# A state space scanned with four states to a step's partitions, weighted sums computed turned, and PSUM banks given out by tables

## The chip, the cores and the metric

The kernel runs on one core of a Trainium2 chip. The metric is the device time of one execution in microseconds, as the median over runs; the profiled execution has a span of its own, which stands beside it in the table below. The engines are TensorE (PE in the rows, PEld its weight loads), VectorE (DVE), ScalarE (ACT), GpSimd (POOL) and SyncE (SP), which here only issues transfers.

## The reference

The input is 16 sequences of 256 tokens with 128 channels. One state-space block is followed by two layers of local attention and a gated feed-forward network; both parts end in a residual and a layer norm.

```
# state space: 256 inner channels, 16 states, over 256 tokens
u     = silu(conv4(x @ in_w + in_b))
delta = softplus((u @ dt1_w + dt1_b) @ dt2_w + dt2_b)
A_bar = exp(delta * A)                          # per channel, token and state
h_t   = A_bar_t * h_(t-1) + (A_bar_t - 1) / A * B * u_t
y     = sum_n C_n * h_n + D * u
x     = layernorm(x + (y * silu(x @ gate_w + gate_b)) @ out_w + out_b)
# two layers: 8 heads of 64, windows of 64 tokens (each looks at itself and the one before)
q, k  = rotary(l2norm(q) * qs, l2norm(k) * ks)
o     = softmax(mask(q k^T * 8)) v
x     = x + o @ wo
x     = x + (a * gelu(g)) @ w2 + b2             # hidden width 341
out   = layernorm(x_in + x)
```

The decay rates A do not depend on the channel. Both kernels compute the scan in differences of u, each step being `(state + du) * decay`, and fold the weights B, C and 1 / A into the matrices with which the states are summed.

## The kernel before

**Tiles and groups.** The sequences go in ten groups of 1, 1, 2, 2, 2, 2, 2, 2, 1, 1 sequences (`SIZES`, L33). The state space runs group by group (`step g`), the attention by tiles of 128 tokens (64 of them over both layers, `TILE`), the feed-forward network by (layer, group), 20 of them (`QUAD`).

**Order.** Every engine executes a list of named steps that is written out in the file (`PE_ORDER`, `ACT_ORDER`, `DVE_ORDER`, `POOL_ORDER`, `SP_ORDER`; `run`, L655); the function of a step waits on semaphores for its inputs and for the buffers it overwrites. An engine works strictly in the order of its list, so a step that waits holds up all that stand behind it.

**State space of a group.** TensorE projects u and the gate (`u_in`, `gate_in`); VectorE convolves (`conv0`, `conv1`); ScalarE applies silu; TensorE computes `rank` and `step_in`; ScalarE computes softplus; VectorE adds up delta (`step_size`, L1041) and the differences of u (`differences`, into `du`). Then there are 16 scan steps, one for each state. Step n has 128 channels on its partitions and, in its columns, two channel halves of each sequence of the group with 257 columns each: 1028 columns for two sequences, 514 for one. ScalarE computes `decay` of the step (L859, a ring of three), VectorE scans (L1062, a ring of three results), and TensorE adds the step's result into the banks YY by `state_y` (L1339): four matmuls of 64 by 64 weights (`diag`, one diagonal block per state, built by GpSimd), two halves of partitions by two channel halves. `skip` (L1331) starts the sum with D u, and `gated`, `mamba_out` and a layer norm end it.

**Attention of a tile.** `qk_in` (bank pair AA) gives q and k; ScalarE squares them (L877), VectorE sums (`sums`, L1119) and multiplies by the rotary tables (`rope`, L1136, L1137), GpSimd computes the norms (`scale`, L764, L768) and adds and scales (`rotate`, L773, L777). `qk_T` transposes into BB, ScalarE copies; `scores` go to BB, VectorE takes `row_max` (L1157), ScalarE the exponentials (`softmax`, L914, into `prob`, of which there is one copy), VectorE the reciprocal of the sums (`inverse`, L1143). `probs_T` transposes the unscaled exponentials, ScalarE copies them to `probT`; `weighted` multiplies them by v (16 matmuls into bank C), VectorE scales the result by the reciprocal (`attended`, L1150, into `o_s`), TensorE transposes it (`out_T`, four matmuls, L1457, into C), ScalarE copies it to `oT` (L924), and `attn_out` multiplies by wo. `v_even`, a copy of v shifted by half a tile, is made by transfers on SP's queue (L715, L716).

**Banks.** `HOLDS` says which of the PSUM banks a step fills: AA takes `qk_in` and two chunks of `up_gate`; BB takes `qk_T`, `scores` and `probs_T` (YY does for odd tiles of the last group); C takes `v_in`, `weighted`, `out_T`; M takes everything else, all three chunks of `up_a` among it. `free` (L1258) waits until the step that last held the bank has been read out.

## Time and profile before

| what | us |
| --- | --- |
| median of 3 runs | 1068.75 |
| their range | 1062.86 to 1068.75 |
| span of the profiled execution | 1068.3 |
| TensorE busy in it | 929.2 |
| VectorE busy | 872.8 |
| ScalarE busy | 786.6 |
| GpSimd busy | 695.8 |

The trace comes from one profiled execution. A row of the instruction groups names the line, the engine, the operation, out<-in with their shapes, the number of instructions, their busy time, the mean of one in ns, and the idle time that the engine spent ahead of them with what ended it. A row of waits reads: this engine at this line waited for that engine at that line, us in total, times, longest. A row of a timeline gives the start, the busy time, the instruction and their number; idle time before it stands in brackets. A window's row gives the busy time of each engine in a stretch, the number of instructions in brackets, and the granted clock of TensorE as a share of full speed.

### The profile page before, as it was taken

Reading aid. Unit: us, or ns where it says so; the run is one execution under the profiler, and the core shown is the slowest. Engines: PE = TensorE matmul, PEld = TensorE weight load, DVE = VectorE, ACT = ScalarE, POOL = GpSimd, SP = SyncE. Lnnn points to the kernel's source line nnn. Section 1 sums busy time; section 2 is a strip of 40 time slices with the busy share of each in tenths; the row PEclk is TensorE's granted clock in tenths of the full one; section 3 lists DMA queues with packets and bytes.
Section 4 is the critical chain, followed back from the end, with each engine's and each line's share of the span. In section 5 each row is a group of like instructions: output and inputs, shape, how many; then the busy total and the mean of one; then the engine's idle time right before and its main releaser. Section 6 shows DMA issues by size and latency. Waiting matters only on the chain. (4 is left out here: it accounts for less than half of the span.)

```text
span 1068.3 us, 25986 instructions
## 1 busy us (share of the span) xinstructions
PE 929.2 (87%) x10152; PEld 560.7 (52%) x10152; DVE 872.8 (82%) x1244; ACT 786.6 (74%) x1897; POOL 695.8 (65%) x386
## 2 busy tenths in 40 slices
PE   5577698899889989999999989998989999987875
PEld 2223345446455565556564646465655666664463
DVE  6788987998889986999999988998898976754542
ACT  5448666886898859886999688877869877783740
POOL 3026615787588775898688859884866677763731
PEclk9788889899999989999999999999999999999986
DMA  7000100010000100000101100100000100110010
GB/s 229 11 6 10 26 1 6 17 33 9 16 16 22 38 20 25 22 24 4 35 12 26 27 13 14 31 21 17 17 22 20 27 6 17 26 27 1 21 31 11
DMA packets 22618, 25.63 MB, mean 24 GB/s; under 512 B 2869, under 2 KB 14815, under 8 KB 22495
## 3 DMA queue, kind: packets, MB, share of 16 engines
q1 hardware_dynamic: 22207, 23.81, 8.6%
q8 instruction: 81, 1.33, 0.5%
q14 instruction: 42, 0.34, 0.1%
q10 hardware_dynamic: 288, 0.14, 0.0%
HBM read 9.26 MB, written 2.10 MB: 11 GB/s over the span
## 5 line engine op out<-in xcount | busy, mean ns | idle before, releaser
L1062 DVE TENSOR_TENSOR_SCAN scan<-du,decay 128x1028 f32<-128x1028 f32 (+1 forms) x160 | 306.3, 1952 | 10.9 <-PE YY L1252 7.3
L768 POOL TENSOR_TENSOR rn<-ssc,expo 128x16 f32<-128x16 f32 x64 | 214.0, 3344 | 5.3
L764 POOL TENSOR_SCALAR ssc<-ss 128x16 f32<-128x16 f32 x64 | 62.4, 975 | 213.4 <-DVE ss L1119 212.8
L914 ACT ACTIVATE prob<-BB,nmax 128x128 f32<-128x128 f32 x472 | 165.7, 380 | 39.4 <-DVE nmax L1157 28.0
L859 ACT ACTIVATE decay<-delta,negA 128x1024 f32<-128x1024 f32 (+1 forms) x160 | 154.2, 986 | 18.4 <-DVE scan L1062 16.5
L773 POOL TENSOR_TENSOR qkc<-qkc,qks 128x1024 f32<-128x1024 f32 x64 | 159.6, 2493 | 2.8 <-DVE qks L1137 2.7
L1252 PE MATMUL YY<-scan,diag 64*64 64x512 f32 (+1 forms) x1280 | 143.1, 538 | 10.9 <-DVE scan L1062 10.9
L777 POOL TENSOR_TENSOR qkc<-qkc,rn 128x1024 f32<-128x1024 f32 x64 | 133.2, 2082 | 5.0
L1252 PE MATMUL AA<-wqkv,hT 128*128 128x512 f32 x256 | 128.8, 627 | 6.0 <-DVE qks L1137 3.1
L914 ACT ACTIVATION_READ_ACCUMULATOR prob<-BB,nmax 128x1 f32 x472 | 104.2, 221 | 0.0
L1119 DVE TENSOR_REDUCE ss<-sq 128x16 f32<-128x1024 f32 x64 | 77.1, 1205 | 29.6 <-ACT sq L877 29.6
L877 ACT ACTIVATE sq<-AA 128x512 f32<-128x512 f32 x128 | 72.4, 605 | 24.6 <-PE AA L1252 24.0
L1157 DVE TENSOR_REDUCE nmax<-BB 128x8 f32<-128x1024 f32 x59 | 71.7, 1215 | 19.9 <-PE BB L1252 19.7
L1252 PE MATMUL M<-hnT,w 128*128 128x512 f32 (+3 forms) x160 | 76.6, 563 | 10.1 <-ACT hid L940 6.2
L1136 DVE TENSOR_TENSOR qkc<-AA,rope_c 128x1024 f32<-128x1024 f32 x64 | 77.7, 1214 | 8.3 <-issue 2.8
L902 ACT ACTIVATE qkT<-BB 128x512 f32<-128x512 f32 x118 | 64.2, 600 | 22.9 <-PE BB L1411 21.7
L1252 PEld LDWEIGHTS C<-v_even,probT 128*64 128x64 f32 x1024 | 65.2, 139 | 26.8 <-issue 23.3
L883 ACT ACTIVATE probT<-BB 128x1024 f32<-128x1024 f32 x59 | 60.6, 1028 | 24.8 <-PE BB L1399 23.6
L1137 DVE TENSOR_TENSOR qks<-AA,rope_s 128x1024 f32<-128x1024 f32 x64 | 77.7, 1214 | 0.0
L1252 PE MATMUL C<-v_even,probT 128*64 128x64 f32 x1024 | 73.8, 226 | 3.0 <-ACT oT L924 1.6
L1252 PE MATMUL C<-wqkv,hT 128*128 128x512 f32 x128 | 70.8, 635 | 4.7 <-ACT oT L924 3.3
L1252 PEld LDWEIGHTS AA<-wqkv,hT 128*128 128x128 f32 x256 | 46.1, 196 | 54.6 <-issue 50.6
(144 smaller groups left out, 1858.8 us busy)
## 6 DMA issues: line engine op xcount, KB each, us to landing
v_even<-v_odd SPq DMA_DIRECT2D x96, 128.0 KB, 2.3
x<-in_x SPq DMA_DIRECT2D x6, 256.0 KB, 3.4
wqkv<-in_wqkv SPq DMA_DIRECT2D x1, 1536.0 KB
xT<-in_xT SPq DMA_DIRECT2D x6, 256.0 KB, 3.0
out<-outb SPq DMA_DIRECT2D x6, 256.0 KB, 2.9
w<-in_w SPq DMA_DIRECT2D x1, 682.0 KB
xT<-in_xT SPq DMA_DIRECT2D x4, 128.0 KB, 2.6
x<-in_x SPq DMA_DIRECT2D x4, 128.0 KB, 3.5
```

What stands on the lines that cost most here:

```text
L768: pool.tensor_tensor(rn[:, q % 2, :], ssc[:, :], expo[:, 0:2 * HEADS], ALU.pow).then_inc(rn_sb, 1)
L773: pool.tensor_tensor(both_qk, both_qk, qks[:, q % 2].rearrange("p a x -> p (a x)"), ALU.add).then_inc(rope_add, 1)
L777: pool.tensor_tensor(all_heads, all_heads, rn[:, q % 2, :].unsqueeze(2).to_broadcast((P, 2 * HEADS, DH)), ALU.mult).then_inc(qk_sb, 1)
L859: act.activation(decay[:, at % A_RING, both(g), 1:], delta[:, both(g), :], ACT.Exp, scale=negA[:, n:n + 1]).then_inc(decay_sb, 1)
L877: act.activation(sq[:, a, :], A[a][:, :], ACT.Square).then_inc(sq_sb, 1)
L914: ins = act.activation(prob[:, h, :], bank_of(q, a)[:, c * P:(c + 1) * P], ACT.Exp, bias=nmax[:, q % 2, h:h + 1], accum_out=den[:, q % 2, ...
L1062: dve.tensor_tensor_scan(state, step, a, 0.0, ALU.add, ALU.mult).then_inc(scan_sb, 1)
L1119: dve.tensor_reduce(ss[:, :], sq[:, :, :].rearrange("p a (h x) -> p (a h) x", x=DH), AX.X, ALU.add).then_inc(ss_sb, 1)
L1136: dve.tensor_tensor(dst_c, src, cos, ALU.mult)
L1137: dve.tensor_tensor(dst_s, src[:, :, :, ::-1, :], sin, ALU.mult).then_inc(rope_mul, 2)
L1157: dve.tensor_reduce(nmax[:, q % 2, :].rearrange("p (c a) -> p a c", a=2), pair(q)[:, :].rearrange("p (a c x) -> p a c x", a=2, x=P), AX.X, ...
L1252: return pe.matmul(dst, lhsT, rhs, start=start, stop=stop, skip_group_check=True)
```

## The change

**Scan steps.** A step now holds four states of 32 channels on the 128 partitions, and four blocks of 257 columns: two channel halves by two blocks of 32 channels. A sequence is done in two parts (one half of the partitions each), a part in four steps (`QUADS`), so a sequence takes 8 steps, a group of two 16, all sequences 128. All steps have 1028 columns. The inputs of a part, the differences (now in `hu`) and delta (now in `th`), are copied to each of the four groups of partitions by transfers on SP's queue: `rep_du` and `rep_delta`, eight transfers each of 32 partitions (64 KB). There are two copies of `du_r` and `delta_r`, one for even and one for odd parts; the transfers of a part wait for the scans of the part before last. The next group's convolution waits for the transfers of `du`, its softplus for those of `delta` (`copied`). The rings of decays and results have two buffers instead of three. `state_y` has four matmuls of 128 rows by 32 columns of weights (`own`, a diagonal block that sums the four states) over 256 columns.

**Attention.** GpSimd multiplies `prob` by the reciprocals in place (`share`), before it is transposed. `weighted` takes v as weights and the turned probabilities as moving data, so that its result stands in the layout of `oT`; ScalarE copies it (`out_copy`). `attended`, `o_s` and `out_T` are gone. `prob` and `probT` have two copies.

**Banks.** A table says for each tile or group which of the pairs A, B and Y a step fills (`PAIR_TABLES`: `qk_in`, `qk_T`, `scores`, `probs_T`, `up_gate`) and which of the banks C and M (`BANK_TABLES`: the rest). What of this a step must wait for is worked out from the order and these tables, as before.

**Orders.** All five lists are written anew. `masks` and `tables` stand at the front of VectorE's list. `share q` stands behind the `rotate` of a later tile in GpSimd's.

```diff
+QUADS = NST // 4
+BLOCKS = 4
+REP = 16 * 8
-A_RING = 3
-R_RING = 3
+A_RING = 2
+R_RING = 2
...
+            def replicate(dst, src, sem, g, n):
+                p = part_at(g, n)
+                seq, r = divmod(n, 2)
+                for j in range(4):
+                    for b in range(2):
+                        lo = r * P // 2 + b * PART
+                        sp.dma_start(dst[j * PART:(j + 1) * PART, p % 2, b * HALF:(b + 1) * HALF],
+                                     src[lo:lo + PART, seq:HALF * SIZES[g]:SIZES[g], :]).then_inc(sem[p % 2], 16)
+            def rep_du(g, n):
+                sp.wait_ge(du_sb, g + 1)
+                if part_at(g, n) >= 2:
+                    sp.wait_ge(scan_sb, QUADS * (part_at(g, n) - 1))
+                replicate(du_r[:, :, :, 1:], hu, du_in, g, n)
...
+            def share(q):
+                pool.wait_ge(rden_sb, q + 1)
+                pool.tensor_tensor(prob[:, q % 2], prob[:, q % 2], rden[:, q % 2, :].unsqueeze(2).to_broadcast((P, HEADS, P)),
+                                   ALU.mult).then_inc(norm_sb, 1)
...
             def decays(g, n):
+                at = step_at(g, n)
+                p = part_at(g, n // QUADS)
...
-                act.wait_ge(delta_sb, g + 1)
-                at = NST * g + n
+                if n % QUADS == 0:
+                    act.wait_ge(delta_in[p % 2], rep_count(p))
                 if at >= A_RING:
                     act.wait_ge(scan_sb, at - A_RING + 1)
-                act.activation(decay[:, at % A_RING, both(g), 1:], delta[:, both(g), :], ACT.Exp,
-                               scale=negA[:, n:n + 1]).then_inc(decay_sb, 1)
+                k = NST + n % QUADS
+                act.activation(decay[:, at % A_RING, :, 1:], delta_r[:, p % 2], ACT.Exp,
+                               scale=negA[:, k:k + 1]).then_inc(decay_sb, 1)
...
             def convolve(g, h):
...
-                    dve.wait_ge(u_sb, g)
+                    copied(dve, du_in, g - 1)
...
             def scan_plain(g, n):
-                state, _, a, step = scan_inputs(g, n)
-                dve.tensor_tensor_scan(state, step, a, 0.0, ALU.add, ALU.mult).then_inc(scan_sb, 1)
+                at, i, state, a = scan_inputs(g, n)
+                dve.tensor_tensor_scan(state.rearrange(flat), du_r[:, i].rearrange(flat), a.rearrange(flat), 0.0,
+                                       ALU.add, ALU.mult).then_inc(scan_sb, 1)
...
-            def attended(q):
-                dve.wait_ge(o_ps, q + 1)
-                dve.wait_ge(rden_sb, q + 1)
...
             def state_y(g, n):
-                at = NST * g + n
+                at = step_at(g, n)
+                seq, r = divmod(n // QUADS, 2)
                 pe.wait_ge(scan_sb, at + 1)
                 for h in range(HALF):
-                    for r in range(2):
-                        ins = mm(Y[r][half(h), 0:tok_of(g)], diag[half(r), h, n, :], scan[half(r), at % R_RING, ab(g, h), 1:],
-                                 False, n == NST - 1)
+                    for b in range(2):
+                        lo = h * P // 2 + b * PART
+                        ins = mm(Y[r][lo:lo + PART, seq * SEQ:(seq + 1) * SEQ], own[:, n % QUADS, r, b * HALF + h, :],
+                                 scan[:, at % R_RING, b * HALF + h, 1:], False, n % QUADS == QUADS - 1)
...
             def probs_T(q):
-                pe.wait_ge(prob_sb, 2 * q + 2)
+                pe.wait_ge(norm_sb, q + 1)
...
-                for h in range(HEADS):
-                    for wd in range(2):
-                        v = (v_even, v_odd)[wd]
-                        ins = mm(C[wd * WIN:(wd + 1) * WIN, h * DH:(h + 1) * DH],
-                                 probT[:, wd, h, :], v[:, q % V_RING, h * DH:(h + 1) * DH], h == 0, h == HEADS - 1)
+                dst = one("weighted", q)
+                for c in range(PAIRS):
+                    for w in range(2):
+                        for a in range(2):
+                            h = 2 * c + a
+                            ins = mm(dst[half(a), c * P + w * WIN:c * P + (w + 1) * WIN],
+                                     (v_even, v_odd)[w][:, q % V_RING, h * DH:(h + 1) * DH], probT[:, q % 2, w, h, :],
+                                     c == 0 and w == 0, c == PAIRS - 1 and w == 1)
...
-            def out_T(q):
-                pe.wait_ge(o_sb, q + 1)
-                free("out_T", q)
-                for c in range(INNER // P):
-                    ins = pe.transpose(C[:, c * P:(c + 1) * P], o_s[:, c * P:(c + 1) * P], ident[:, :])
...
             def up_a(f, c):
...
-                mm(M[0:n, 0:tok_of(g)], w1[:, l, lo:lo + n], bk(hnT, g)).then_inc(upa_ps, 1)
+                mm(one("up_a", NCH * f + c)[0:n, 0:tok_of(g)], w1[:, l, lo:lo + n], bk(hnT, g)).then_inc(upa_ps, 1)
```

From the new orders, the start of VectorE's, of GpSimd's and of SP's:

```diff
+masks 0, differences 0, tables 0, step_size 0, scan 0 0, scan 0 1, scan 0 2, scan 0 3, scan 0 4, scan 0 5, scan 0 6,
+scan 0 7, gated 0, mamba_sum 0, mamba_norm 0, conv0 1, conv1 1, differences 1, sums 0, rope 0, sums 1, rope 1,
+step_size 1, scan 1 0, scan 1 1, scan 1 2, scan 1 3, scan 1 4, scan 1 5, scan 1 6, scan 1 7, row_max 0, row_max 1,
+gated 1, inverse 0, mamba_sum 1, inverse 1, mamba_norm 1, conv0 2, conv1 2, sums 2, rope 2, sums 3, rope 3,
+differences 2, step_size 2, row_max 2, scan 2 0, scan 2 1, attn_sum 0, inverse 2, scan 2 2, scan 2 3, ffn_stats 0,
...
+ffn_rstd 1, rotate 5, scale 6, residual 1, share 4, rotate 6, scale 7, share 5, rotate 7, share 6, scale 8, rotate
+8, scale 9, share 7, rotate 9, scale 10, share 8, rotate 10, scale 11, ffn_rstd 2, share 9, rotate 11, mamba_rstd 3,
...
+load_xT 1, rep_du 0 0, rep_du 0 1, rep_delta 0 0, rep_delta 0 1, load_xT 2, v_even 0, v_even 1, rep_du 1 0, rep_du 1
+1, rep_delta 1 0, rep_delta 1 1, load_xT 3, v_even 2, rep_du 2 0, rep_du 2 1, rep_delta 2 0, rep_delta 2 1, v_even
+3, rep_delta 2 2, rep_du 2 2, rep_delta 2 3, rep_du 2 3, load_xT 4, v_even 4, v_even 5, rep_du 3 0, rep_du 3 1,
```

## Rows read from the trace of the kernel before

**Rows 1.** the page, part 1: busy us of each engine, share of span, instructions.

```profile
PE 929.2 (87%) x10152; PEld 560.7 (52%) x10152; DVE 872.8 (82%) x1244; ACT 786.6 (74%) x1897; POOL 695.8 (65%) x386
```

**Rows 2.** three windows: us, busy us of each engine, TensorE clock, DMA share, GB/s.

```profile
0.00:158.00 158.00, 105.85 (x916) 50.24 (x916) 130.38 (x167) 96.82 (x181) 54.48 (x36) 0.85 0.16 48
158.00:850.00 692.00, 643.30 (x7211) 388.61 (x7207) 622.00 (x835) 560.08 (x1348) 519.34 (x262) 0.99 0.08 20
850.00:1068.30 218.30, 180.05 (x2032) 121.91 (x2030) 120.45 (x243) 129.70 (x369) 122.02 (x88) 0.92 0.08 18
```

**Rows 3.** waits over the whole span: us in total, times, longest us.

```profile
POOL ssc L764 <- DVE ss L1119: 212.8, 40, 31.5
...
DVE scan L1062 <- PE YY L1252: 7.3, 6, 2.5
```

**Rows 4.** groups by shape: busy us, mean ns of one, idle time before them.

```profile
L1062 DVE TENSOR_TENSOR_SCAN scan<-du,decay 128x1028 f32<-128x1028 f32 x96 | 229.5, 2417 | 4.9 <-PE YY L1252 4.1 <-ACT decay L859 0.5
...
L859 ACT ACTIVATE decay<-delta,negA 128x1024 f32<-128x1024 f32 x96 | 109.1, 1158 | 5.6 <-DVE scan L1062 5.5
...
L1252 PE MATMUL YY<-scan,diag 64*64 64x512 f32 x768 | 101.1, 619 | 0.0
...
L1062 DVE TENSOR_TENSOR_SCAN scan<-du,decay 128x514 f32<-128x514 f32 x64 | 76.7, 1254 | 6.0 <-PE YY L1252 3.2 <-ACT decay L859 1.9 <-issue 0.8
...
L1150 DVE TENSOR_TENSOR o_s<-C,rden 128x512 f32<-128x512 f32 x64 | 43.7, 683 | 15.7 <-PE C L1252 14.7
...
L1252 PE MATMUL YY<-scan,diag 64*64 64x256 f32 x512 | 42.0, 415 | 10.9 <-DVE scan L1062 10.9
L1457 PE MATMUL C<-ident,o_s 128*128 128x128 f32 x256 | 41.7, 286 | 4.0 <-DVE o_s L1150 3.8
...
L1252 PEld LDWEIGHTS YY<-u,dt_w 128*32 128x32 f32 x80 | 1.7, 114 | 11.8 <-ACT u L827 7.3 <-issue 4.3
```

**Rows 5.** timeline of TensorE (start us, us): `rank` of group 2.

```profile
88.19 0.64 PE L1252 MATMUL YY<-u,dt_w 128*32 128x256 f32 x8
```

**Rows 6.** the page, part 5: the last product of GpSimd's `rotate`.

```profile
L777 POOL TENSOR_TENSOR qkc<-qkc,rn 128x1024 f32<-128x1024 f32 x64 | 133.2, 2082 | 5.0
```

**Rows 7.** duration of one, ns: minimum, median, maximum (of a tile, of a line).

```profile
L1062 DVE TENSOR_TENSOR_SCAN scan<-du,decay x160: 1169/2268/4391, 18.1 to 859.4; 128x1028 f32<-128x1028 f32 x96, 128x514 f32<-128x514 f32 x64
...
L777 POOL TENSOR_TENSOR qkc<-qkc,rn x64: 1899/1902/3781, 79.7 to 1018.4; 128x1024 f32<-128x1024 f32 x64
```

**Rows 8.** timelines of VectorE: groups 0, then the ends of group 2.

```profile
16.47 0.76 DVE L1041 SCALAR_TENSOR_TENSOR delta<-YY,th 128x256 f32<-128x256 f32 x2 [1.50 <-ACT th L850]
...
18.14 18.02 DVE L1062 TENSOR_TENSOR_SCAN scan<-du,decay 128x514 f32<-128x514 f32 x16 [0.92 <-ACT decay L859]
...
100.73 10.45 DVE L1062 TENSOR_TENSOR_SCAN scan<-du,decay 128x1028 f32<-128x1028 f32 x3
...
118.46 2.29 DVE L1062 TENSOR_TENSOR_SCAN scan<-du,decay 128x1028 f32<-128x1028 f32 x1
...
158.37 1.29 DVE L1084 TENSOR_TENSOR gate<-YY,gate 128x512 f32<-128x512 f32 x2 [0.71 <-PE YY L1252]
```

**Rows 9.** timeline of SP's queue: start us, us, issues.

```profile
16.52 27.06 SPq L666 DMA_DIRECT2D xT<-in_xT  x2
...
215.19 0.59 SPq L716 DMA_DIRECT2D v_even<-v_odd  x1
...
238.24 0.46 SPq L715 DMA_DIRECT2D v_even<-v_odd  x1
```

**Rows 10.** the page, part 6: KB each, us from issue to landing.

```profile
v_even<-v_odd SPq DMA_DIRECT2D x96, 128.0 KB, 2.3
```

**Rows 11.** waits from 950 us to the end.

```profile
DVE hid L1203 <- PE M L1252: 15.4, 8, 6.3
...
PEld M L1252 <- DVE hid L1203: 8.1, 6, 1.7
```

**Rows 12.** one window of 50 us, columns as in rows 2.

```profile
450.00:500.00 50.00, 49.87 (x600) 29.72 (x599) 48.07 (x49) 38.45 (x102) 47.70 (x20) 1.00 0.09 22
```

More of the change, by code:

```diff
@@ L258 @@
-scan 3 12, scan 3 13, sums 10, scan 3 14, scan 3 15, row_max 9, inverse 8, gated 3, ffn_stats 2, attended 8,
-mamba_sum 3, ffn_norm 2, rope 11, mamba_norm 3, row_max 10, sums 11, conv0 4, inverse 9, attended 9, hidden 2 0,
-conv1 4, rope 12, sums 12, row_max 11, hidden 2 1, sums 13, inverse 10, hidden 2 2, attended 10, rope 13,
-differences 4, ffn_sum 2, step_size 4, attn_sum 3, rope 14, sums 14, row_max 12, scan 4 0, inverse 11,
-attended 11, ffn_stats 3, scan 4 1, scan 4 2, ffn_norm 3, inverse 12, row_max 13, rope 15, sums 15, scan 4 3,
@@ L283 @@
-inverse 32, attended 32, scan 6 14, scan 6 15, attn_sum 9, row_max 33, gated 6, ffn_stats 9, sums 35,
-mamba_sum 6, inverse 33, ffn_norm 9, mamba_norm 6, rope 35, row_max 34, final_stats 3, attended 33, conv0 7,
-conv1 7, hidden 9 0, rope 36, row_max 35, sums 36, differences 7, hidden 9 1, final_out 3, hidden 9 2,
-inverse 34, rope 37, attended 34, sums 37, step_size 7, ffn_sum 9, inverse 35, rope 38, attended 35, row_max 36,
-sums 38, scan 7 0, attn_sum 10, scan 7 1, inverse 36, rope 39, row_max 37, ffn_stats 10, scan 7 2, scan 7 3,
@@ L1056, in scan_inputs @@
[L1056 to L1058 removed]
+                    g0 = next(i for i in range(GROUPS) if at - R_RING < step_at(i, 0) + QUADS * len(parts_of(i)))
+                    if is_last(g0, at - R_RING - step_at(g0, 0)):
+                        dve.wait_ge(y_ps, 2 * HALF * (g0 + 1))
+                    else:
+                        dve.wait_ge(scan_used, at - R_RING + 1 - g0)
@@ L1189, in ffn_norm @@
                 l, g = QUAD[f]
+                rows = tiles(one("shift", f)[:, :])
                 dve.wait_ge(f_rstd, f + 1)
@@ L1243, in _ @@
             with dve.Else():
-                run("DVE", {**steps, "scan": scan_general})
+                run("DVE", {**steps, "scan": scan_general, "differences": same})
         @block.tensor
@@ L1290, in u_in @@
+            def free(step, *args):
+                for last, of in HELD[step, args]:
+                    pe.wait_ge(*release(last, *of))
             def u_in(g):
```

825 lines of the change are left out of this document (423 added, 402 removed).

## Prediction

> **What bounds the kernel now.** I read the page's busy times first, then three stretches cut where the work changes, then the waits. The page [rows 1] shows no engine that alone fills the span: TensorE 929 of 1068.3 us, VectorE 873, ScalarE 787, GpSimd 696. Cut in three [rows 2], it is a head (to 158 us) with little but the state space of groups 0 to 2, a middle to 850 us in which TensorE is busy 643.3 of 692 us (93%) and VectorE 622.0 (90%), and a tail in which the state space has run out and TensorE falls to 180 of 218. So the middle is set by TensorE with VectorE close behind; the head by one chain on VectorE (convolution, step size, scans); the tail by hand-overs between engines. GpSimd is the one engine with room: of its idle time 212.8 us end on VectorE's sums [rows 3].
>
> **Scans and their contraction.** Today 96 scans of 1028 columns and 64 of 514 take 229.5 + 76.7 us [rows 4]; afterwards there are 128 of 1028, at 2.417 us 309 us: nothing saved on VectorE. What changes is TensorE's share of a step. A step of a two-sequence group costs 101.1 / 96 = 1.05 us, of a one-sequence group 42.0 / 64 = 0.66 us [rows 4]. The new step has four matmuls of 128 rows, 32 columns of weights, 256 columns moved: exactly the form of `rank`, whose eight records take 0.64 us together [rows 5]. So 128 x 0.64 = 82 us against 143: 61 us less, of it 5 x 16 x (1.05 - 0.64) + 2 x (16 x 0.66 - 8 x 0.64) = 44 us in the middle (groups 3 to 9). Decays fall from 160 to 128 with the same columns; ScalarE, 560 of 692 us in the middle [rows 2], does not bind there, so I count that at nothing. Rings of two instead of three: the next decay (1.16 us [rows 4]) fits under a scan, and a contraction of 0.64 us under the next; with three buffers scans wait 7.3 us for TensorE in all [rows 3], and with two I let that stay, since each contraction is shorter. Without that cover a step would stand 0.6 us.
>
> **Weighted sums turned.** `attended` goes (43.7 us of VectorE, 0.683 us a tile) and the transposes of `out_T` go (41.7 us of TensorE, 0.65 us a tile) [rows 4]; the copy behind them stays as `out_copy`, and `weighted` keeps its sixteen matmuls. In their place GpSimd gets `share`, one product of 1024 columns by a broadcast a tile. It has the form of line 777: 2.08 us in the mean [rows 6], 1.90 at the least, 3.78 at the most [rows 7]; 64 x 2.08 = 133 us, bounds 122 and 242. GpSimd goes to some 829 us. Queued behind `share` there are `scale` and `rotate` of later tiles, two tiles ahead in the new order, so the added latency is covered as long as GpSimd is not full.
>
> **What share does to the scans.** Scans read both inputs from SBUF, and so does GpSimd's product. Today an undisturbed scan of 1028 lasts 2.29 us [rows 8], the mean is 2.417 [rows 4], the longest 4.391 [rows 7]: 96 x 0.127 = 12 us lost beside the 128 products of `rotate`. With 64 more I take half of that, 6 us (5 in the middle); the bounds are nothing and 64 x 2.10 = 134. The Trainium skill (SBUF — State Buffer, Who interferes with whom) says that a VectorE instruction with two SBUF inputs and a GpSimd instruction that reads SBUF lock each other out for the whole instruction. The trace agrees: 4.391 is 2.29 plus about one product of line 777. By that rule with every `share` meeting a scan, the sum would stand at the upper bound.
>
> **Transfers in front of the scans.** A part needs eight transfers of du and eight of delta, all from SP. An issue there takes 0.46 to 0.59 us [rows 9]; I take 0.5. A copy between SBUF tiles lands 2.3 us after its issue [rows 10], and a decay of 1024 columns takes 1.16 us [rows 4]. So from `step_size` to the first scan 8 x 0.5 + 2.3 + 1.2 = 7.5 us where du went ahead, and 15.5 us from `differences` where 16 du transfers stand in front. Today the first scan of group 0 follows delta by 0.9 us (16.47 + 0.76 to 18.14) [rows 8].
>
> **Head.** Group 0: SP still issues loads at 16.5 us [rows 9]; from 17 us 24 x 0.5 + 2.3 + 1.2 puts the first scan at 32.5 instead of 18.1: +14. Its scans (16 in 18.0 us today [rows 8], 8 x 2.29 = 18.3 then) change nothing. `masks` and `tables`, moved to the front of VectorE, fit in while ScalarE still works on softplus: nothing, and 2 us if they don't. Group 1: the new order puts two tiles' `sums` and `rope` between `differences` and `step_size`, so du is covered and delta's 7.5 us are not: +7 against 0.9. Group 2: `step_size` follows `differences` at once and only one `row_max` stands before the scans, so of 15.5 us some 10 are idle. Together +31. Against it: `attended` of the first tiles is gone (2 us), and today the 16 scans of group 2, 37 us of work, last from 100.7 to 158.4 with waits on TensorE between them [rows 8]; shorter contractions give some 6 back. I take +23, bounds +10 and +35.
>
> **Middle.** Some 45 of the 64 tiles lie in it by the order lists. TensorE: 643 - 44 - 45 x 0.65 = 570. GpSimd: 519 + 45 x 2.08 = 613. VectorE: 622 - 45 x 0.683 + 5 = 596, plus the wait before each group's first scan. There the new orders put 4 to 5 us of VectorE work into the 7.5 us, so 3 us a group, 21 us: 617. In later parts SP starts when the scans of the part before last are done: 16 x 0.5 + 2.3 + 1.2 = 11.5 us against four scans (9.2 us) and the attention work between them, which mostly covers it. So VectorE 617 and GpSimd 613 lead, TensorE follows. Banks by table and two copies of `prob` and `probT` take away waits on one bank, so I let the leading engine keep the 93% that TensorE has today: 617 / 0.93 = 663 us, 29 less than 692. Should the clock sag to the 0.92 of the tail [rows 2], where TensorE is busy 82%, its 570 become 613 (times 0.99 / 0.92), still not over the others.
>
> **Tail.** The last 14 tiles lose 0.65 us each of TensorE: 9 us. One bank M holds all chunks of the up projection today; in the last 118 us weight loads wait 8.1 us for `hid` and VectorE 15.4 us for the next chunk [rows 11]. With C and M in turn I take 8 back. `share` puts 1.9 us on a tile's chain and `attended` with `out_T` take 1.33 off: +0.6 in each of some five rounds that hang on each other, +3. Together -14; bounds 0 and -25.
>
> **Sum.** 1068.3 + 23 - 29 - 14 = 1048.3 us for the profiled execution, whose span is 0.4 us under the median of the runs (1068.75): 1049.
>
> **Rivals.**
> *Denser.* With banks free the leading engine reaches 97%: middle 617 / 0.97 = 636 (-56), tail -20, head +15: 1007. For it: TensorE reaches 49.87 of 50 us in one window [rows 12]. Against: four engines between 560 and 617 leave less slack to fit into than 643 with 519. Chance 0.20.
> *VectorE was the bound already.* It falls only from 622 to 617 with its new waits; if the middle hangs on it at today's 90%, 617 / 0.90 = 686: 1068.3 + 23 - 6 - 14 = 1071. For it: VectorE has 90% today next to TensorE's 93%. Against: part of its idle time is waiting for TensorE's banks, as with `hid` [rows 11]. Chance 0.20.
> *The transfers set the pace (slower).* If a part's 11.5 us are not covered by work between scans, each of the 24 later parts costs VectorE 11.5 - 9.2 = 2.3 us, 55 us: (617 + 55) / 0.93 = 723, +31 instead of -29: 1108. It turns the sign from 0.8 us a part on (0.8 x 24 / 0.93 = 21, more than the 20 gained). For it: SP works in order, and the v_even copies stand in the same queue. Against: 692 / 24 = 29 us pass per part in the middle. Chance 0.14.
> *share and scans collide.* Half of the upper bound in the middle, 45 x 2.10 / 2 = 47 us on VectorE: 664 / 0.93 = 714: 1099. Against: the mean scan lies only 0.13 us over the undisturbed one today. Chance 0.06.
> *The new contractions don't run side by side.* With eight weight loads of 0.114 us [rows 4] exposed in each step, 128 x 0.91 = 117 us, some 90 of them in the middle: 660 / 0.93 = 710, and 1095 in all. Against it: `rank` has the same form and takes 0.64 us for its eight records [rows 5]. Chance 0.05. The Trainium skill (TensorE: Matmul & The Clock Gate, The mechanism) says that a weight load overlaps running matmuls only where the row group differs, and these four share all rows. By that rule this rival would be the case to expect; the trace speaks against it.
>
> **How the numbers follow.** My own case has 0.35, 1049 with 1030 to 1066 as its own range. A change under 1%, some 11 us, can't be told from none here. Faster (under 1058): 0.35 x 0.85 + 0.20 and a little of the others, 0.52. Within 1%: the rest of my case and most of the second rival, 0.23. Slower: 0.25. The range leaves out the best of the denser case and the worst of the transfers: 1000 to 1098.
>
> **What would show it.** Right: `state_y` at 0.6 to 0.7 us a step; VectorE near 840, GpSimd near 830, TensorE near 825 us busy; the first scan of group 0 at 30 to 34 us and group 2 gated near 180. Wrong: scans whose mean is over 2.6 us (collision), VectorE waiting over 60 us on du or delta transfers (transfers), or VectorE over 92% in the middle with GpSimd under 85% (second rival).

## The result and the profile after

The changed kernel takes 1214.26 us (median, 1210.68 to 1218.09) against 1065.8 for the kernel before in the same comparison: 1.139 times as long, 95% interval 1.134 to 1.143. The forecast was 1049, with a range of 1000 to 1098. The profiled execution lasts 1208.9 us against 1068.3.

The busy times of the page, which answer [rows 1]:

```profile
PE 897.5 (74%) x9640; PEld 554.1 (46%) x9640; DVE 896.5 (74%) x1151; ACT 786.0 (65%) x1869; POOL 833.3 (69%) x451
```

Every engine is busy for about as long as before, except GpSimd (833 for 696); VectorE is so too, although the 43.7 us of `attended` are gone. Most of the 140 us that the span has grown is idle time. The windows, cut at the same places of the work as [rows 2] (the head ends where `gated` of group 2 starts, the tail begins a little ahead of the last scan), have the columns of that group:

```profile
0.00:195.50 195.50, 93.78 (x788) 46.28 (x790) 129.22 (x155) 92.00 (x166) 58.94 (x42) 0.78 0.31 82
195.50:1012.00 816.50, 634.58 (x6868) 391.73 (x6866) 653.44 (x772) 560.66 (x1321) 622.54 (x308) 0.89 0.20 48
1012.00:1208.90 196.90, 169.14 (x1988) 116.11 (x1988) 113.89 (x225) 133.35 (x383) 151.78 (x102) 0.94 0.08 19
```

The head takes 195.5 us for 158, the middle 816.5 for 692, the tail 196.9 for 218.3: +37.5, +124.5 and -21.4. In the middle no engine is full: VectorE 653 of 816.5 us (80%), TensorE 635 (78%), GpSimd 622.5 (76%), and TensorE's granted clock is 0.89 of full speed in the mean, so it stood at the lower of its two levels (1.2 for 2.4 GHz) for a part of the time; before it was 0.99.

The groups by shape (busy us, mean ns, idle time ahead of them), beside [rows 4, 6]:

```profile
L1152 DVE TENSOR_TENSOR_SCAN scan<-du_r,decay 128x1028 f32<-128x1028 f32 x128 | 340.8, 2688 | 88.3 <-ACT decay L944 36.7 <-issue 35.7 <-PE YY L1339 12.0
...
L850 POOL TENSOR_TENSOR qkc<-qkc,qks 128x1024 f32<-128x1024 f32 x64 | 170.3, 2661 | 0.2 <-DVE qks L1232 0.2
L854 POOL TENSOR_TENSOR qkc<-qkc,rn 128x1024 f32<-128x1024 f32 x64 | 158.6, 2477 | 5.0
L944 ACT ACTIVATE decay<-delta_r,negA 128x1024 f32<-128x1024 f32 x128 | 146.7, 1155 | 136.4 <-DMA delta_r<-th 83.6 <-DVE scan L1152 52.1
L859 POOL TENSOR_TENSOR prob<-prob,rden 128x1024 f32<-128x1024 f32 x64 | 140.9, 2202 | 103.9 <-DVE rden L1238 103.9
...
L1339 PE MATMUL YY<-scan,own 128*32 128x256 f32 x1024 | 96.6, 466 | 109.0 <-DVE scan L1152 108.8
```

A scan takes 2688 ns in the mean for 2417, the two products of `rotate` (L850, L854) 2661 and 2477 ns, the second 2082 before, and `share` (L859) 2202. In front of the scans VectorE stands idle for 88.3 us. The contraction costs 96.6 us for 101.1 + 42.0 in [rows 4].

Where that idle time lies is seen at group 3: the timelines of VectorE, of SyncE's queue (start, us, issues) and of ScalarE, in this order:

```profile
217.36 2.49 DVE L1121 TENSOR_TENSOR hu<-u 128x1024 f32<-128x1024 f32 x1
219.77 1.28 DVE L1130 SCALAR_TENSOR_TENSOR th<-YY,th 128x512 f32<-128x512 f32 x2
224.12 0.73 DVE L1281 TENSOR_SCALAR hn<-M,f_mv,f_rs 128x128 f32<-128x128 f32 x2 [3.07 <-POOL f_rs L828]
224.76 1.21 DVE L1214 TENSOR_REDUCE ss<-sq 128x16 f32<-128x1024 f32 x1
225.89 1.22 DVE L1244 TENSOR_REDUCE nmax<-BB 128x8 f32<-128x1024 f32 x1
239.75 2.30 DVE L1152 TENSOR_TENSOR_SCAN scan<-du_r,decay 128x1028 f32<-128x1028 f32 x1 [12.65 <-issue]
```

```profile
219.88 10.93 SPq L776 DMA_DIRECT2D du_r<-hu  x16
230.90 0.54 SPq L767 DMA_DIRECT2D v_even<-v_odd  x1
231.57 10.70 SPq L776 DMA_DIRECT2D delta_r<-th  x16
```

```profile
238.52 2.19 ACT L944 ACTIVATE decay<-delta_r,negA 128x1024 f32<-128x1024 f32 x2 [16.35 <-DMA delta_r<-th]
```

`differences` ends at 219.85 and `step_size` at 221.05. From 219.88 on SyncE issues the sixteen transfers of du, 0.68 us each, then a copy of `v_even`, and only from 231.57 on those of delta. The first decay starts at 238.52, and the first scan at 239.75, 18.7 us behind `step_size`; VectorE had 3 us of other work in that time, waited 3.07 us for GpSimd and then idled 12.65 in front of the scan.

### The profile page after: what moved, and what is told of

Its sections match the earlier page's. It is cut to its first block, busy times and chain, and to the rows that moved or that the text cites. A ratio compares the mean times of both kernels' runs of the same rounds, so it can differ in the third digit from the quotient of the medians.

```text
span 1208.9 us, 25276 instructions
## 1 busy us (share of the span) xinstructions
PE 897.5 (74%) x9640; PEld 554.1 (46%) x9640; DVE 896.5 (74%) x1151; ACT 786.0 (65%) x1869; POOL 833.3 (69%) x451
## 4 chain that ended last, share of the span: by engine, by line
POOL 38%; issue 19%; PE 15%; DVE 12%; ACT 8%; SPq 7%; DMA 1%; POOLq 0%; DVEq 0%; ACTq 0%
POOL rn L845 11%; POOL qkc L854 8%; POOL qkc L850 6%; SPq L776 6%; POOL prob L859 5%; DVE scan L1152 4%; PE C L1339 3%; POOL ssc L841 3%; PE M L1339 3%; PE YY L1339 3%; ACT prob L998 2%; PE BB L1339 2%; PE AA L1339 2%; DVE hu L1115 2%; POOL x L869 1%
## 5 line engine op out<-in xcount | busy, mean ns | idle before, releaser
L1152 DVE TENSOR_TENSOR_SCAN scan<-du_r,decay 128x1028 f32<-128x1028 f32 x128 | 340.8, 2688 | 88.3 <-ACT decay L944 36.7
L944 ACT ACTIVATE decay<-delta_r,negA 128x1024 f32<-128x1024 f32 x128 | 146.7, 1155 | 136.4 <-DMA delta_r<-th 83.6
L859 POOL TENSOR_TENSOR prob<-prob,rden 128x1024 f32<-128x1024 f32 x64 | 140.9, 2202 | 103.9 <-DVE rden L1238 103.9
L1339 PE MATMUL YY<-scan,own 128*32 128x256 f32 x1024 | 96.6, 466 | 109.0 <-DVE scan L1152 108.8
L850 POOL TENSOR_TENSOR qkc<-qkc,qks 128x1024 f32<-128x1024 f32 x64 | 170.3, 2661 | 0.2 <-DVE qks L1232 0.2
L854 POOL TENSOR_TENSOR qkc<-qkc,rn 128x1024 f32<-128x1024 f32 x64 | 158.6, 2477 | 5.0
L998 ACT ACTIVATE prob<-AA,nmax 128x128 f32<-128x128 f32 x288 | 101.1, 382 | 13.4 <-DVE nmax L1244 13.0
L1339 PE MATMUL BB<-wqkv,hT 128*128 128x512 f32 x136 | 72.7, 661 | 7.4 <-ACT prob L998 5.4
L998 ACT ACTIVATE prob<-BB,nmax 128x128 f32<-128x128 f32 x200 | 70.1, 380 | 9.3 <-DVE nmax L1244 9.1
L998 ACT ACTIVATION_READ_ACCUMULATOR prob<-AA,nmax 128x1 f32 x288 | 64.0, 222 | 0.0
L1339 PE MATMUL AA<-wqkv,hT 128*128 128x512 f32 x112 | 58.3, 646 | 2.6 <-ACT probT L969 0.9
L1115 DVE SCALAR_TENSOR_TENSOR hu<-upre,pv,hu 128x512 f32<-128x512 f32 (+1 forms) x60 | 52.6, 877 | 2.1
L969 ACT ACTIVATE probT<-AA 128x1024 f32<-128x1024 f32 x28 | 28.9, 1031 | 37.5 <-PE AA L1481 37.3
L963 ACT ACTIVATE sq<-BB 128x512 f32<-128x512 f32 x68 | 38.6, 611 | 15.5 <-PE BB L1339 13.7
```

The source lines that it names most:

```text
L850: pool.tensor_tensor(both_qk, both_qk, qks[:, q % 2].rearrange("p a x -> p (a x)"), ALU.add).then_inc(rope_add, 1)
L854: pool.tensor_tensor(all_heads, all_heads, rn[:, q % 2, :].unsqueeze(2).to_broadcast((P, 2 * HEADS, DH)), ALU.mult).then_inc(qk_sb, 1)
L859: pool.tensor_tensor(prob[:, q % 2], prob[:, q % 2], rden[:, q % 2, :].unsqueeze(2).to_broadcast((P, HEADS, P)), ALU.mult).then_inc(norm_s ...
L944: act.activation(decay[:, at % A_RING, :, 1:], delta_r[:, p % 2], ACT.Exp, scale=negA[:, k:k + 1]).then_inc(decay_sb, 1)
L998: ins = act.activation(prob[:, q % 2, h, :], bank_of("scores", q, a)[:, c * P:(c + 1) * P], ACT.Exp, bias=nmax[:, q % 2, h:h + 1], accum_o ...
L1115: dve.scalar_tensor_tensor(out=hu[:, ab(g, h), :], in0=upre[:, ab(g, h), c:c + SEQ], scalar=col("conv_w", k + c), in1=hu[:, ab(g, h), :], ...
```

## The experiments

The differences below are to the changed kernel (1214) or to the kernel that is named; every run has its own runs of the kernel before beside it, whose medians lie between 1065.9 and 1069.7. Two theories stood at the start: T, that transfers issued one by one keep the scans waiting, and S, that `share` costs by GpSimd's time and by what it does to VectorE.

**A quarter of the issues** (`few_issues`)**.**

```diff
-                for j in range(4):
-                    for b in range(2):
-                        lo = r * P // 2 + b * PART
-                        sp.dma_start(dst[j * PART:(j + 1) * PART, p % 2, b * HALF:(b + 1) * HALF],
-                                     src[lo:lo + PART, seq:HALF * SIZES[g]:SIZES[g], :]).then_inc(sem[p % 2], 16)
+                for b in range(2):
+                    sp.dma_start(dst[:, p % 2, b * HALF:(b + 1) * HALF],
+                                 src[:, seq:HALF * SIZES[g]:SIZES[g], :]).then_inc(sem[p % 2], 16)
```

> The changed kernel, with two transfers of 128 partitions (256 KB) for each copy of du or delta where it has eight of 32 partitions (64 KB): same bytes, a quarter of the issues. The channels are then not regrouped, so what is scanned is not the reference's; the work is the same. Theory T (SyncE's serial issues, 0.63 us each, stand between step_size and the scans): the 77.7 us that VectorE idles before the first scan of a part fall under 25, the first scan of group 0 starts at 26 us instead of 37, and as every engine works strictly in order the gain is larger than those waits: 1214 becomes 1100 to 1130. Theory S (share on GpSimd sets the pace, by its time and by the scans it holds up): only the head gets shorter, 1214 becomes 1165 to 1185, and the scans keep their mean of 2.69 us.

Measured 1161.35, 53 us less, between the two forecasts and close to that of S. The scans' row:

```profile
L1150 DVE TENSOR_TENSOR_SCAN scan<-du_r,decay 128x1028 f32<-128x1028 f32 x128 | 334.8, 2643 | 32.0 <-PE YY L1337 11.6 <-ACT decay L942 10.8 <-issue 9.4
```

The idle time ahead of the scans falls from 88.3 to 32.0 us, 56 us, and the time by nearly the same. The scans stay long (2643 ns). So T holds for a third of the loss; the gain beyond the waits themselves that it had foretold did not come.

**No product in share, and both** (`no_share`, `few_no_share`)**.**

```diff
             def share(q):
                 pool.wait_ge(rden_sb, q + 1)
-                pool.tensor_tensor(prob[:, q % 2], prob[:, q % 2], rden[:, q % 2, :].unsqueeze(2).to_broadcast((P, HEADS, P)),
-                                   ALU.mult).then_inc(norm_sb, 1)
+                pool.engine_nop().then_inc(norm_sb, 1)
```

> The changed kernel, with the product of share left out (GpSimd only waits for the reciprocals and passes the signal on), so the probabilities stay undivided; all waits are kept. Theory T: GpSimd had slack, 1195 to 1210. Theory S: GpSimd loses 141 us, the scans fall from a mean of 2.69 us towards 2.42, and the time falls by 80 us or more, to 1100 to 1135.

> Both: a quarter of the issues, and no product in share. If either theory alone holds, this is within 20 us of its own kernel (few_issues or no_share). If the two are parts of one loss, they add up: 1214 minus both gains, about 1020 to 1060, and TensorE's clock is back near 0.95.

Measured 1170.82 and 1111.08: 43 us less, and 103 less together, so the two gains add up (53 + 43 = 96). Both theories hold, S for half of what it had foretold, and some 42 us over the kernel before belong to neither. The scans without the product:

```profile
L1151 DVE TENSOR_TENSOR_SCAN scan<-du_r,decay 128x1028 f32<-128x1028 f32 x128 | 328.1, 2591 | 79.8 <-ACT decay L943 50.8 <-issue 23.6 <-PE YY L1338 2.7
```

They fall only from 2688 to 2591 ns, 13 us in all, and not towards 2.42 us as S had it. So most of the 43 us is not the scans' stretch. Part 4 of the page, the chain of work that ended last as shares of the span, points at GpSimd's work itself; here are the changed kernel's and then that of the run without the product:

```profile
POOL 38%; issue 19%; PE 15%; DVE 12%; ACT 8%; SPq 7%; DMA 1%; POOLq 0%; DVEq 0%; ACTq 0%
```

```profile
POOL 23%; PE 22%; issue 18%; DVE 13%; ACT 12%; SPq 9%; DMA 1%; DVEq 0%; POOLq 0%; ACTq 0%
```

**share on VectorE** (`share_on_dve`)**.** GpSimd's order loses `share`.

```diff
                 dve.reciprocal(rden[:, q % 2, :], den[:, q % 2, :]).then_inc(rden_sb, 1)
+                dve.wait_ge(rden_sb, q + 1)
+                dve.tensor_tensor(prob[:, q % 2], prob[:, q % 2], rden[:, q % 2, :].unsqueeze(2).to_broadcast((P, HEADS, P)),
+                                  ALU.mult).then_inc(norm_sb, 1)
```

> The changed kernel, with the product of share done by VectorE right behind its reciprocal: nothing is left out. VectorE gets 64 products of about 1.2 us (as rope's), 77 us, GpSimd loses 141. Theory S: the loss was GpSimd's time and its hold on the scans; the scans' mean falls to about 2.45 us and the time to 1130 to 1170. Theory T: VectorE carries 77 us more on the path and the time goes to 1230 or more.

Measured 1216.26. The rows of the scans and of the product:

```profile
L1147 DVE TENSOR_TENSOR_SCAN scan<-du_r,decay 128x1028 f32<-128x1028 f32 x128 | 331.5, 2618 | 73.8 <-ACT decay L939 37.0 <-issue 32.9 <-DMA du_r<-hu 3.1
...
L1235 DVE TENSOR_TENSOR prob<-prob,rden 128x1024 f32<-128x1024 f32 x64 | 103.3, 1615 | 2.2
```

The product takes 1615 ns on VectorE, 103 us in all; the scans shorten a little, to 2618 ns, and what GpSimd gives back is spent again. Neither forecast was met; theory S had taken VectorE's price at 77 us and the scans' recovery for larger.

**share gone as a step** (`share_gone`)**.** The waits of the changed kernel (us in all, times, longest) put 103.9 us of idle GpSimd in front of `share`, in the first of these rows; the second is ScalarE's wait for the transfers of delta:

```profile
POOL prob L859 <- DVE rden L1238: 103.9, 20, 25.5
ACT decay L944 <- DMA delta_r<-th: 83.6, 10, 19.6
```

The question was whether `scale` and `rotate`, queued behind that wait, lose by it. The reciprocal passes the signal, and GpSimd's order has no `share`.

```diff
-                dve.reciprocal(rden[:, q % 2, :], den[:, q % 2, :]).then_inc(rden_sb, 1)
+                dve.reciprocal(rden[:, q % 2, :], den[:, q % 2, :]).then_inc(norm_sb, 1)
```

> The changed kernel without share as a step: the reciprocal on VectorE passes the signal to probs_T itself (the probabilities stay undivided). no_share, where GpSimd still waits for the reciprocals in its order, took 1171. If GpSimd's waiting in front of share (103.9 us in the changed kernel) holds up scale and rotate behind it, 1130 to 1150. If not, 1165 to 1175.

Measured 1164.7 against 1170.82 with the wait kept: the place in GpSimd's order costs some 6 us, near the forecast for no hold-up.

**The old state space in the new orders** (`old_state`, with `_rings2`, `_no_share` and `_share_gone` behind it)**.** The functions of the state space come from the kernel before; the new orders drive them like this:

```diff
+def old(steps):
+    r = []
+    for step, args in steps:
+        if step in ("decay", "scan", "state_y") and SIZES[args[0]] == 1:
+            r += [(step, (args[0], 2 * args[1] + i)) for i in range(2)]
+        elif not step.startswith("rep_"):
+            r.append((step, args))
+    return r
```

> The changed kernel with its orders, its bank tables, its turned weighted sums and share, but with the state space of the kernel before: a step is one state, no transfers of du or delta, rings of three, state_y with 64 by 64 weights, 16 steps of 514 columns for a one-sequence group. (The path for rates near zero, which these inputs do not take, is left out.) So far a quarter of the issues gave 53 us back, no product in share 43, both 103; 42 of the 145 us are open. Theory R1: all that is left is the new state space too (landings, SyncE's order, rings of two); then only share is left as a loss and the time is 1085 to 1110. Theory R2: the open 42 us are in the new orders and banks; then 1140 to 1160.

> old_state with rings of two for decays and scan results, as the new orders were written for. If rings of two cost something of their own (R1), 10 to 20 us more than old_state; if the orders already space the steps so that two are enough, within 5 us of it.

> old_state without the product in share (the probabilities stay undivided, the waits are kept). R1: the new attention without GpSimd's product gains what TensorE and VectorE lost in work: 1030 to 1065, under the kernel before. R2: about 1100, as with few_no_share.

> old_state without share as a step in the same way. old_state_no_share took 1112. If the waiting holds up what stands behind it, 1075 to 1095, and the rest to 1066 is that of orders and banks; if not, 1105 to 1115.

Measured 1169.46; 1194.26 with rings of two; 1112.05 without the product; 1116.49 without the step. So the new orders with the turned sums are 104 us slower even with the old scans, more than either theory had foretold and nearer R2: 57 of it `share`, and 46 that neither transfers nor `share` explain. Rings of two cost 25 us more; the waits of the scans for TensorE, first with three buffers, then with two:

```profile
DVE scan L1126 <- PE YY L1291: 18.6, 8, 3.9
```

```profile
DVE scan L1126 <- PE YY L1291: 57.1, 32, 7.6
```

**Neither transfers nor share** (`no_transfers_no_share`)**.**

```diff
+ORDER["SP"] = [x for x in ORDER["SP"] if not x[0].startswith("rep_")]
...
-                    act.wait_ge(delta_in[p % 2], rep_count(p))
+                    act.wait_ge(delta_sb, g + 1)
...
-                    dve.wait_ge(du_in[p % 2], rep_count(p))
+                    dve.wait_ge(du_sb, g + 1)
```

> The changed kernel without any transfer of du or delta (the scans read zeros set once at the start, so what is scanned is not the reference's) and without the product in share; a part's first decay waits for step_size alone, the first scan for differences. few_no_share took 1111. R1 with landings and SyncE's queue as the rest: 1065 to 1085. R2: 1095 to 1110, since only some 3 us a group are left in transfers.

Measured 1098.2, 73 us under `no_share` and where R2 had it. The scans' row:

```profile
L1153 DVE TENSOR_TENSOR_SCAN scan<-du_r,decay 128x1028 f32<-128x1028 f32 x128 | 328.2, 2593 | 11.5 <-issue 4.8 <-PE YY L1339 4.2 <-ACT decay L944 2.4
```

The scans idle for 11.5 us, and each still takes 2593 ns for 2417: 32 us over the kernel before (1065.9 beside this run) are left, and the scans are still lengthened.

**The new state space alone, in the old orders** (`state_only`, `state_only_no_transfers`)**.** A step, the transfers, `own` and the 8 steps of a one-sequence group as in the change; banks, `attended`, `out_T` and orders as before, the transfers put into SyncE's order where their inputs were done in the trace of before.

> The kernel before with the new state space alone: its orders, its banks, its attended and out_T stay; a step has four states of 32 channels, the transfers of du and delta stand in SyncE's list where differences, step_size and the scans of before end, one-sequence groups have 8 steps, rings of three. Theory A (the attention part with its orders is the larger loss): the transfers cost their head start and little else, 1085 to 1115. Theory B (the new state space costs the same wherever it stands): the head and the issues are paid in full and the scans' queue holds TensorE, above 1140.

> state_only (1200) without the transfers of du and delta (the scans read zeros set once at the start): the new scan steps if their inputs cost nothing. VectorE idled 114 us before the first scans of parts there. Theory A: those waits are the whole loss, one for one, 1075 to 1095. Theory B: the old orders do not suit the new steps in other ways, above 1110. If TensorE's saving on the steps (61 us of matmuls) comes through, under 1050.

Measured 1199.78 with the transfers and 1076.26 without. The scans' rows, with and then without:

```profile
L1173 DVE TENSOR_TENSOR_SCAN scan<-du_r,decay 128x1028 f32<-128x1028 f32 x128 | 300.3, 2374 | 119.5 <-issue 77.7 <-ACT decay L963 23.2 <-DMA du_r<-hu 16.5
```

```profile
L1175 DVE TENSOR_TENSOR_SCAN scan<-du_r,decay 128x1028 f32<-128x1028 f32 x128 | 306.8, 2426 | 8.9 <-ACT decay L964 4.0 <-PE YY L1369 2.8 <-issue 1.9
```

119.5 us of idle time in front of the scans against 8.9, a difference of 111 us, for 124 us of time. So the new state space, with its transfers put at these places, costs nearly as much in the old orders (130 us) as the whole change does in the new ones (theory B of the first run), and its waits for the transfers are nearly all of that (theory A of the second). Without them the new steps are as slow as the old ones and 8 us more (1.008, 1.005 to 1.011): TensorE's saving, forecast at 61 us, is worth nothing in that order.

**GpSimd's time, or its reading** (`before_product`, `before_memset`)**.** A product like that of `share`, on data of its own, behind every `rotate` of the kernel before; and two fills (`pool.memset(spare[:, :, :], 0.5)`) in its place, which take about as long as an undisturbed product and read nothing. The product:

```diff
                                    ALU.mult).then_inc(qk_sb, 1)
+                pool.wait_ge(spare_sb, q + 1)
+                pool.tensor_tensor(spare[:, :, :], spare[:, :, :], expo[:, 0:HEADS].unsqueeze(2).to_broadcast((P, HEADS, P)),
+                                   ALU.mult).then_inc(spare_sb, 1)
```

> The kernel before with a loose product of 1024 columns on GpSimd behind every rotate (on data of its own; nobody waits for it): the time of share and its contention with VectorE without its place in the chain. If share costs by GpSimd's time and by holding up scans, 1100 to 1120 (no product in share gave 43 to 57 us). If it costs by its place in the chain of a tile, at most 1085.

> The kernel before with two loose fills of 1024 columns on GpSimd behind every rotate, in place of before_product's loose product: about the same GpSimd time (a fill of 2048 columns takes 1.81 us in the trace of before, the product 1.90 undisturbed), but it reads nothing. before_product took 1134. Theory L (two operations that read SBUF exclude each other on VectorE and GpSimd): at most 1085, and VectorE's scans of 1028 columns keep their mean of 2.42 us. Theory G (GpSimd's time is what counts): 1115 to 1135.

Measured 1133.8 and 1087.41, 1.060 (1.057 to 1.064) and 1.018 (1.011 to 1.025) times the kernel before: +64 us and +19. The first lies above both of its forecasts. The scans and the added operations, with the product and then with the fills:

```profile
L1068 DVE TENSOR_TENSOR_SCAN scan<-du,decay 128x1028 f32<-128x1028 f32 x96 | 254.6, 2677 | 5.6 <-PE YY L1258 5.3 <-ACT decay L865 0.2
...
L783 POOL TENSOR_TENSOR parts<-parts,expo 128x1024 f32<-128x1024 f32 x64 | 159.2, 2487 | 0.0
```

```profile
L1069 DVE TENSOR_TENSOR_SCAN scan<-du,decay 128x1028 f32<-128x1028 f32 x96 | 236.9, 2495 | 2.6 <-PE YY L1259 2.3
...
L785 POOL MEMSET parts<- 128x1024 f32 x64 | 61.3, 957 | 3.7
L783 POOL MEMSET parts<- 128x1024 f32 x64 | 60.8, 951 | 0.0
```

Nobody waits for the product, and GpSimd had over 350 us of room, yet it costs about 1 us of time a tile. Beside it the scans go from 2417 to 2677 ns and the product itself from 1.90 undisturbed to 2487; beside the fills the scans take 2495, and the fills their undisturbed time. The fills take 122 us of GpSimd for the product's 159, of which the stretch is a part. Theory L holds for the larger part, though the fills cost 2 us more than its bound and lengthen the scans a little: about 45 of the 64 us go with the reading, the stretch of both engines' operations included. The Trainium skill (SBUF — State Buffer, Who interferes with whom) says that a VectorE instruction with two SBUF inputs contends with a GpSimd instruction that reads SBUF and not with one that only writes it. Product and fill show that difference here, 2677 against 2495 ns a scan; why the scans beside the fills are still 78 ns over those of the kernel before stays open.

**The same for the rest of the new orders** (`before_no_rotate`, `plan_no_rotate`)**.** The kernel before, and the new orders with the old scans and no `share`, both without the two products of `rotate`.

```diff
-                pool.tensor_tensor(both_qk, both_qk, qks[:, q % 2].rearrange("p a x -> p (a x)"), ALU.add).then_inc(rope_add, 1)
+                pool.engine_nop().then_inc(rope_add, 1)
...
-                pool.tensor_tensor(all_heads, all_heads, rn[:, q % 2, :].unsqueeze(2).to_broadcast((P, 2 * HEADS, DH)),
-                                   ALU.mult).then_inc(qk_sb, 1)
+                pool.engine_nop().then_inc(qk_sb, 1)
```

> The kernel before without the two products of rotate on GpSimd (q and k stay unrotated and unscaled, so the scores are not the reference's): the base for plan_no_rotate. GpSimd loses some 290 us. Theory L: VectorE's lengthened operations go and the time falls a little, 1030 to 1060. Theory O (orders and banks): as low, since TensorE bounds it.

> old_state_share_gone (the new orders, banks and turned sums with the old state space and no share; 1116) without the two products of rotate. It stands 47 us over the kernel before although attended and out_T are gone. Theory L: the new orders let scans and rotate meet (VectorE's operations are lengthened by 87 us there and by 36 in before); without the products it is within 15 us of before_no_rotate, or under it. Theory O: the new orders and banks make engines wait for each other by themselves; it stays 35 us or more above before_no_rotate.

Measured 1049.04 and 1050.68. Without these products the old orders gain 19 us and the new ones 66, and the 47 us between them are gone, as theory L had it. In the trace of `plan_no_rotate`, as in that of `before_no_rotate`, a scan takes 2.31 to 2.32 us.

**All three out** (`all_three_out`)**.** `no_transfers_no_share` with the edit above.

> The changed kernel without transfers, without the product of share and without the two products of rotate (so no_transfers_no_share, 1098, less rotate): only its orders, banks, turned sums, rings of two and the new scan steps are left. before_no_rotate took 1049, plan_no_rotate (old scans, rings of three) 1051. If transfers and the exclusion between GpSimd and VectorE are the whole loss: within 15 us of 1049, or below it by what TensorE's saving is worth. If the rings of two or the orders cost something beside them: 1070 or more.

Measured 1019.06, 0.955 (0.951 to 0.959) of the kernel before and 30 us under `before_no_rotate`. Its scans:

```profile
L1152 DVE TENSOR_TENSOR_SCAN scan<-du_r,decay 128x1028 f32<-128x1028 f32 x128 | 290.8, 2301 | 13.3 <-PE YY L1338 5.8 <-issue 4.5 <-ACT decay L943 2.6
```

With 2301 ns a scan and 13.3 us idle there is nothing left of the loss, in spite of rings of two. The 30 us are not a gain of the change as it stands, since transfers and `share` are work that it needs and `before_no_rotate` still does its own `attended`. Beside `plan_no_rotate` (1050.68), which has the same orders, banks and turned sums with the old scans, the new scan steps are worth 32 us here, where in the old orders they were worth nothing. This run too takes GpSimd's time away with its reading.

## Why the prediction was wrong

**Middle.** This is the step that failed: the share of busy time that the leading engine was to keep, with the stalls of the middle put at 21 us of waits and 5 us of lengthened scans. GpSimd's busy time was close, 613 us forecast and 622.5 found. TensorE's 570 was found as 634.6 at a granted clock of 0.89 for 0.99; scaled by the clocks, which is an estimate, that is 634.6 x 0.89 / 0.99 = 570.5. VectorE's 617 was 596 of work and 21 of waits; found were 653 of work, and 46.5 us of idle time ahead of the scans. About half of the 57 us of work beyond the forecast lies in the scans of the middle:

```profile
L1152 DVE TENSOR_TENSOR_SCAN scan<-du_r,decay 128x1028 f32<-128x1028 f32 x94 | 261.5, 2797 | 46.5 <-issue 24.8 <-ACT decay L944 10.9 <-PE YY L1339 10.6
```

But "let the leading engine keep the 93%" gave 663 us; even with the 653 found it gives 703, and the leading engine kept 80% of 816.5. The 93% was taken from TensorE in an order in which a scan lost 0.13 us in the mean beside GpSimd's products and no scan waited for a transfer. Both stalls came anew. How much of the middle each takes shows in the stretch from `gated` of group 2 to the start of the last scan, with the columns of [rows 2]: the kernel before, the changed kernel, the same without the product of `share` (`no_share`), without the transfers too (`no_transfers_no_share`), and without `rotate`'s products too (`all_three_out`):

```profile
158.37:859.40 701.03, 652.09 (x7335) 393.88 (x7336) 631.40 (x846) 568.67 (x1372) 521.33 (x264) 0.99 0.08 20
195.55:1018.20 822.65, 638.74 (x6968) 394.58 (x6964) 659.64 (x780) 565.50 (x1338) 628.66 (x310) 0.89 0.20 48
192.81:978.50 785.69, 631.91 (x6968) 390.66 (x6964) 638.48 (x780) 565.28 (x1338) 527.88 (x265) 0.90 0.21 51
164.88:903.00 738.12, 619.46 (x6944) 382.90 (x6944) 632.51 (x780) 562.90 (x1336) 532.22 (x265) 0.92 0.08 20
156.19:831.60 675.41, 591.92 (x6968) 366.23 (x6964) 586.68 (x779) 559.55 (x1338) 281.17 (x170) 0.97 0.09 21
```

So `share` takes 37 us of the middle and the transfers 48, which leaves 37 over the kernel before where 29 under it were forecast; `rotate`'s products take 63.

**What share does to the scans** was mis-sized: 6 us on top of what `rotate` did before. Found: 128 scans at 2688 ns, 0.40 us each over the undisturbed 2.29 (51 us, for 128 x 0.127 = 16 at the mean of before), and `rotate`'s products are lengthened too. The longest scan of [rows 7], 4391 ns, was read right (2.29 and about one product), and the changed kernel has the same longest scan, with a median (2299 ns) that is undisturbed:

```profile
L1152 DVE TENSOR_TENSOR_SCAN scan<-du_r,decay x128: 2242/2299/4390, 37.1 to 1018.2; 128x1028 f32<-128x1028 f32 x128
```

What was taken as fixed is how often a scan is lengthened. That goes with the order: without the product of `share` the new orders still lengthen the scans (2591 ns), so most of the stretch belongs to `rotate` in its new place and not to `share`, whose product by itself adds 13 us. The rival "share and scans collide" had a chance of 0.06 and half of the meetings; its price, 50 us over the forecast, is near the 43 that `share` cost, but the mechanism is only in part the right one, since most of that is not the scans' stretch.

**Transfers in front of the scans.** From the end of `differences` to the first scan 15.5 us were worked out, and 18.7 and 19.9 found at groups 2 and 3: the issue was 0.6 us and more instead of 0.5, and the landing 2.0 for 2.3:

```profile
du_r<-hu SPq DMA_DIRECT2D x256, 64.0 KB, 2.0
```

The first scan of group 0 came at 37.15 us for 32.5. In the middle 3 us of idle time a group were taken; groups 4 to 9 idle 2.9 to 5.9 us, near that, but group 3 idles 12.65. All told the transfers cost 48 us in the middle (above) where 21 were counted. The rival "the transfers set the pace" came near in price, 59 us over the forecast for the 53 and 73 found, but by luck: it put the waits before the later parts of a group, which hardly wait, and they lie before the first ones. The head grew by 37.5 us, beyond its bound of 35.

**Scans and their contraction.** The price of a step was right: 0.64 us at the higher clock, 1.08 at the lower, 0.755 in the mean, as in these two steps of group 3:

```profile
242.11 1.08 PE L1339 MATMUL YY<-scan,own 128*32 128x256 f32 x8 [16.77 <-DVE scan L1152]
...
249.56 0.64 PE L1339 MATMUL YY<-scan,own 128*32 128x256 f32 x8
```

So the rival that its weight loads don't overlap fell. It was wrong to count TensorE's 44 us in the middle as a gain: TensorE was 93% busy, yet the steps alone with free inputs gave nothing in the old orders (1076).

**Rings of two** were counted at nothing; with the old scans in the new orders they cost 25 us. In the changed kernel their share is open, since rings of three were not tried there; its scans wait 12.0 us for TensorE, where those of the old scans with rings of two wait 57.1.

**Weighted sums turned** and **Tail.** `share` itself takes 2202 ns for 2080, and the tail is 21 us shorter for the 14 forecast, inside its bounds. That the turned sums and the banks gain something is not shown: `plan_no_rotate` has both, no `attended`, no `out_T` and no `share`, and takes as long as `before_no_rotate` (1050.68 and 1049.04).

**The rivals were weighed as if one at most would happen.** Two slow ones, the transfers and `share`, came true together. With both out the new orders still lose 32 us (1098.2), and a time under that of the kernel before is seen only where `rotate`'s products are out too.

What stays open: how much of the 66 us that `rotate` costs in the new orders, and of the 43 of `share`, is the reading and how much GpSimd's time and their place in a tile's chain, since no fills were run in their place; the fills show it for the kernel before alone. Open too is how much of the loss is TensorE's lower clock (0.878 over the whole span for 0.954 before) and how much only its consequence: no run separates them.

## What to carry to other kernels

In this case a share of busy time belonged to an order, not to an engine: before carrying it over to new orders, ask which stalls the old one had been arranged around. GpSimd's idle time isn't free room where VectorE works from SBUF with two inputs; a read of SBUF added there was paid here with about 1 us a tile, a fill with 0.3. Copies that stand in front of a chain are priced by their serial issues (0.6 us each here) from the first of them to the first user, and two rivals of the same sign can both come true.

## What the runs showed of the hardware that was not expected

A product of GpSimd that nobody waits for made the kernel 6% slower (1133.8 for 1069.7), and fills of about the same length 1.8%. Two transfers of 256 KB, 128 partitions each, land 2.7 to 2.9 us after their issue, and eight of 64 KB 2.0 us after theirs, so fewer and larger ones were at the scan sooner:

```profile
du_r<-hu SPq DMA_DIRECT2D x64, 256.0 KB, 2.7
delta_r<-th SPq DMA_DIRECT2D x64, 256.0 KB, 2.9
```
